# A vision tower's first two stages: weights prepared without element-wise loads, pixel rows laid at every eighth partition

## The chip, the cores and the metric

The kernel runs on one core of one Trainium2 chip. The metric is the device time of one execution in microseconds (us); the kernel before takes 3578.59 us, the median of three runs.

## The reference, cut to what matters

```python
# x [64,3,224,224]; patches of 16 x 16, so 14 x 14 = 196 an image, each 768 long
patches = x.reshape(B,3,14,16,14,16).transpose(0,2,4,1,3,5).reshape(B,196,768)
h = einsum('bnd,de->bne', patches, W_embed) + b_embed + pos_embed      # [64,196,256]
h = concatenate([cls_tok, h], axis=1)                                  # 197 rows an image
h = h + attention(layernorm(h))  # qkv = x @ W_qkv.T + b_qkv; softmax_kernel(q), (k) with proj_mat
                                 # proj = einsum('bhnd,fd->bhnf', data, proj_mat) * 16 ** -0.25
                                 # out @ W_proj.T + b_proj
h = h + moe_ffn(layernorm(h))    # 32 experts, top 2, capacity 946 rows, gelu
```

## The kernel before, in words

Five stages follow one another, each a block that begins when every engine is through with the one before: `prepare`, `embed`, `attend`, `experts`, `finish`. The change touches the first two alone.

`prepare` (lines 174 to 311) loads and turns the weights. SP's queue issues w_qkv, w_proj, b1, gate_w, b_proj, gate_b; then 512 biases one to a partition (L211), the class token (L212), two rows of v biases, and the 64 x 16 projection turned element by element, once for each of 8 heads (L218); then it stores the class rows (L222). TensorE turns w_qkv, w_proj and b1 after one wait for all eight first loads (L252). ScalarE rounds each to its high half, VectorE takes the low half, so that a product of three matmuls (`three`, L114) has full precision. ScalarE's queue has by then issued the pixels of group 0 (L272, eight loads) and w_embed (L273).

`embed` (lines 314 to 498) goes over 64 images in 8 groups of 8. A group's pixels lie in `raw[p]`, p = group mod 2: [112 partitions, 3 channels, 3584], where partition b * 14 + ph holds patch row ph of image b. So one image is one load of 588 KB into 14 neighbouring partitions, 42 runs of 14336 bytes (`load`, L357). For each of 14 patch columns w ("units"), GpSimd (for w = 6 and 13 VectorE) gathers the unit's pixels into `patch` (L349), TensorE turns it in six pieces (L419), ScalarE and VectorE split it (L455, L472), TensorE forms 18 products (L116 to L118) and VectorE adds bias and position into `h_out` (L477), 14 partitions an image. When a group is done SP stores each image's 196 rows to `h_rows` (L378). SP's own order is: bias and eight copies of the positions (L361, L363), pixels of group 1, seven fills of the slot table (L368) and four of sum rows (L370), and then for every group g from 2 on: wait until the last unit of group g - 2 has been gathered, issue the eight loads of group g (L359), wait for its sums, issue the eight stores of group g - 2. VectorE adds the bias to the positions (L466) after the low half of w_embed (L464) and before its first unit.

Of the kernel before, what the change touches and what calls it, by code (L numbers as in the profile page):

```python
# [37 lines left out]
GROUP = 8  # L38
GP = GROUP * GRID
# [81 lines left out]
def tower_kernel(nc, x, cls_tok, w_embed, b_embed, pos_embed, w_qkv, b_qkv, w_proj, b_proj,  # L121
# [8 lines left out]
    with ExitStack() as ctx:  # L130
# [6 lines left out]
        with ExitStack() as attn_ctx:  # L137
# [12 lines left out]
            with ExitStack() as embed_ctx:  # L150

                early = dict(
                    empty=embed_ctx.enter_context(nc.sbuf_tensor("empty", [128, EMPTY_SLOTS, ENTRY], U32)),
                    zero_rows=embed_ctx.enter_context(nc.sbuf_tensor("zero_rows", [SP, 2, D], F32)),
                    raw0=embed_ctx.enter_context(nc.sbuf_tensor("raw0", [GP, CHANNELS, PATCH * SIDE], F32)),
                    we_raw=embed_ctx.enter_context(nc.sbuf_tensor("we_raw", [128, PCH, D], F32)),
                    raw0_loaded=embed_ctx.enter_context(nc.semaphore("raw_loaded0")),
                    we_loaded=embed_ctx.enter_context(nc.semaphore("we_loaded")))
                prepare(nc, keep, early, x, w_embed, w_qkv, b_qkv, w_proj, b_proj, proj_mat, gate_w, gate_b, b1,
                        cls_tok, h_rows)  # L160
                embed(nc, keep, early, x, b_embed, pos_embed, h_rows, slot_table, sum_rows)
# [12 lines left out]
def prepare(nc, keep, early, x, w_embed, w_qkv, b_qkv, w_proj, b_proj, proj_mat, gate_w, gate_b, b1,  # L174
            cls_tok, h_rows):
    ident, b1_cols = keep["ident"], keep["b1_cols"]
    QCH = 3 * D // 128
    with ExitStack() as ctx:
        def sb(name, shape, dt):
# [5 lines left out]
        wqkv_raw = sb("wqkv_raw", [128, QCH, D], F32)  # L185
        wp_raw = sb("wp_raw", [128, KCH, D], F32)
        pb_raw = sb("pb_raw", [128, 512], F32)
        bv_raw, bv_hi = sb("bv_raw", [BR, D], F32), sb("bv_hi", [BR, D], F32R)
        b1_raw = sb("b1_raw", [EXPERTS, HIDDEN], F32)
        cls_sb = sb("cls_sb", [IMAGES + 1, D], F32)  # L190
        empty_f = sb("empty_f", [128, ENTRY], F32)
        empty, zero_rows = early["empty"], early["zero_rows"]
        ps = [ctx.enter_context(nc.psum_tensor(f"prep_ps{i}", [128, 512], F32)) for i in range(5)]
        w_loaded, pb_zeroed, pb_loaded, cls_loaded, stored = (
            sem("w_loaded"), sem("pb_zeroed"), sem("pb_loaded"), sem("cls_loaded"), sem("prep_stored"))
        ident_zeroed, ident_ready, small = sem("ident_zeroed"), sem("ident_ready"), sem("small_step")
        turned, hi_ready, lo_ready, empty_ready, pool_step = (
            sem("turned"), sem("prep_hi"), sem("prep_lo"), sem("empty_ready"), sem("prep_pool_step"))
        block = ctx.enter_context(nc.Block())

        @block.sync
        def _(sp):
            sp.dma_start(wqkv_raw[:, :, :], w_qkv.rearrange("(m p) k -> p m k", p=128)).then_inc(w_loaded, 16)
            sp.dma_start(wp_raw[:, :, :], w_proj.rearrange("(m p) k -> p m k", p=128)).then_inc(w_loaded, 16)
            sp.dma_start(b1_raw[:, :], b1).then_inc(w_loaded, 16)
            sp.dma_start(keep["gw"][:, :, :], gate_w.rearrange("(k p) e -> p k e", p=128)).then_inc(w_loaded, 16)
            sp.dma_start(keep["bp"][:, :], b_proj.partition_broadcast(128)).then_inc(w_loaded, 16)
            for t in range(2):
                sp.dma_start(keep["gb"][:, t, :], gate_b.partition_broadcast(128)).then_inc(w_loaded, 16)
            with nc.allow_non_contiguous_dma(reason="512 biases, one a partition"):  # L210
                sp.dma_start(keep["bqk"][:, :], b_qkv[0:512].rearrange("(m p) -> p m", p=128)).then_inc(w_loaded, 16)  # L211
            sp.dma_start(cls_sb[:, :], cls_tok[0, 0, :].partition_broadcast(IMAGES + 1)).then_inc(cls_loaded, 16)  # L212
            sp.wait_ge(pb_zeroed, 2)
            for r in (0, BR - 1):
                sp.dma_start(bv_raw[r:r + 1, :], b_qkv[2 * D:3 * D].partition_broadcast(1)).then_inc(pb_loaded, 16)
            with nc.allow_non_contiguous_dma(reason="64 x 16 projection, transposed, once a head"):
                for h in range(128 // HEAD):
                    sp.dma_start(pb_raw[h * HEAD:(h + 1) * HEAD, h * FEATS:(h + 1) * FEATS],  # L218
                                 proj_mat.rearrange("f d -> d f")).then_inc(pb_loaded, 16)
            sp.wait_ge(cls_loaded, 16)  # L220

            sp.dma_start(h_rows.rearrange("(i n) d -> i n d", n=TOKENS)[:, 0, :], cls_sb[:, :]).then_inc(stored, 16)  # L222
            sp.wait_ge(stored, 16)

        @block.gpsimd
        def _(pool):
            link = linker(pool, pool_step, 0)
            pool.memset(pb_raw[:, :], 0.0).then_inc(pb_zeroed, 1)
            pool.memset(bv_raw[:, :], 0.0).then_inc(pb_zeroed, 1)
            pool.memset(ident[:, :], 0.0).then_inc(ident_zeroed, 1)  # L230
            pool.wait_ge(ident_zeroed, 1)
            pool.affine_select(out=ident[:, :], in_=ident[:, :], compare_op=ALU.not_equal, fill=1.0,
                               base=0, pattern=[[-1, 128]], channel_multiplier=1).then_inc(ident_ready, 1)
            pool.iota(keep["expert_no"][:, :], pattern=[[1, EXPERTS]], base=0, channel_multiplier=0,
# [15 lines left out]
        def _(pe):  # L250
            pe.wait_ge(ident_ready, 1)
            pe.wait_ge(w_loaded, 16 * 8)  # L252

            for k in range(KCH):
                for m in range(QCH):
                    n = k * QCH + m
                    pe.transpose(ps[n // 4][:, n % 4 * 128:n % 4 * 128 + 128],
                                 wqkv_raw[:, m, k * 128:(k + 1) * 128], ident[:, :])
            for k in range(KCH):
                for m in range(KCH):  # L260
                    n = k * KCH + m
                    last = pe.transpose(ps[3][:, n * 128:n * 128 + 128],
                                        wp_raw[:, m, k * 128:(k + 1) * 128], ident[:, :])
            for c in range(FCH):
                last = pe.transpose(ps[4][:, c * EXPERTS:(c + 1) * EXPERTS], b1_raw[:, c * 128:(c + 1) * 128],
                                    ident[0:EXPERTS, 0:EXPERTS])
            last.then_inc(turned, 1)

        @block.scalar
        def _(act):  # L270
            for b in range(GROUP):
                act.dma_start(early["raw0"][b * GRID:(b + 1) * GRID, :, :], images_in(x, 0, b)).then_inc(early["raw0_loaded"], 16)  # L272
            act.dma_start(early["we_raw"][:, :, :], w_embed.rearrange("(j p) e -> p j e", p=128)).then_inc(early["we_loaded"], 16)  # L273
            act.wait_ge(turned, 1)
            for i in range(3):
                act.activation(keep["wqkv_hi"][:, :, :].rearrange("p k m -> p (k m)")[:, i * 512:(i + 1) * 512],
                               ps[i][:, :], ACT.Copy).then_inc(hi_ready, 1)
            act.activation(keep["wp_hi"][:, :, :].rearrange("p k m -> p (k m)"), ps[3][:, :], ACT.Copy).then_inc(hi_ready, 1)
            act.activation(b1_cols[:, :, :], ps[4][:, 0:FCH * EXPERTS].rearrange("p (c e) -> p e c", e=EXPERTS),
                           ACT.Copy).then_inc(hi_ready, 1)  # L280
            act.wait_ge(pb_loaded, 16 * 10)
            act.activation(bv_hi[:, :], bv_raw[:, :], ACT.Copy).then_inc(hi_ready, 1)

            act.activation(keep["pb_hi"][:, :], pb_raw[:, :], ACT.Copy, scale=float(HEAD) ** -0.25).then_inc(hi_ready, 1)
            act.wait_ge(hi_ready, 7)

        @block.vector
        def _(dve):

            dve.memset(empty_f[:, :], 0.0).then_inc(lo_ready, 1)  # L290
            dve.wait_ge(lo_ready, 1)
            dve.memset(empty_f[:, 0:1], float(ROWS + SLOTS)).then_inc(lo_ready, 1)
            dve.wait_ge(lo_ready, 2)
            dve.tensor_copy(empty[:, :, :], empty_f[:, :].unsqueeze(1).to_broadcast([128, EMPTY_SLOTS, ENTRY])).then_inc(empty_ready, 1)
            dve.wait_ge(empty_ready, 1)
            for i in range(4):
                dve.wait_ge(hi_ready, i + 1)
                hi = keep["wqkv_hi"] if i < 3 else keep["wp_hi"]
                lo = keep["wqkv_lo"] if i < 3 else keep["wp_lo"]
                at = slice(i % 3 * 512, i % 3 * 512 + 512)  # L300
                dve.tensor_tensor(lo[:, :, :].rearrange("p k m -> p (k m)")[:, at], ps[i][:, :],
                                  hi[:, :, :].bitcast(F32).rearrange("p k m -> p (k m)")[:, at],
                                  ALU.subtract).then_inc(lo_ready, 1)
            dve.wait_ge(hi_ready, 7)
            dve.scalar_tensor_tensor(keep["pb_lo"][:, :], pb_raw[:, :], float(HEAD) ** -0.25,
                                     keep["pb_hi"][:, :].bitcast(F32), ALU.mult, ALU.subtract).then_inc(lo_ready, 1)

            dve.tensor_copy(keep["bv"][0:BR - 1, :], bv_hi[0:BR - 1, :].bitcast(F32))
# [1198 lines left out]
```

## Time and profile before

| | us |
|---|---|
| median of 3 runs (lowest, highest) | 3578.59 (3577.77, 3582.66) |
| span of the profiled execution | 3592.5 |
| prepare, in the profiled execution | 0 to 70.0 |
| embed | 70.0 to 468.0 |
| attend, experts and finish | 468.0 to 3592.5 |

Durations below are of that one profiled execution, whose span is 13.9 us (0.4%) above the median. A stage's end is where the next stage's first instruction or DMA issue starts. In the profile PE is TensorE (matmul), PEld its weight loads, DVE VectorE, ACT ScalarE, POOL GpSimd, SPq and ACTq the instruction streams that issue DMAs; "DMA share" is the mean busy share of the core's 16 DMA engines.

### The profile page before, as it was taken

The page shows a single profiled execution, that of the slowest core. Times are in us where ns is not written, and L with a number is a line of the kernel's source. Part 1 is how long each engine was busy: PE and PEld are TensorE (multiplying, and loading weights), DVE is VectorE, ACT ScalarE, POOL GpSimd, SP SyncE. Part 2 cuts the span into 40 slices and gives each one's busy share as a digit, 9 for nine tenths or more (in the row PEclk, how much of TensorE's full clock was granted, in tenths as well). Part 3 has the DMA queues.
Part 4 walks back from the last instruction along what each step waited for, and adds up shares of the span by engine and source line. Part 5 has one row for each costly group of instructions (what it writes and reads, how often), then busy time and mean ns, then how long its engine had stood idle before and what let it go on. Part 6 is the DMA issues. An engine that isn't in the chain of part 4 may idle for free. (4 is left out here: it accounts for less than half of the span.)

```text
span 3592.5 us, 72918 instructions
## 1 busy us (share of the span) xinstructions
PE 3238.9 (90%) x23896; PEld 2974.8 (83%) x23896; DVE 2186.3 (61%) x4797; ACT 1519.6 (42%) x2779; POOL 1554.7 (43%) x2555
## 2 busy tenths in 40 slices
PE   0888979999999999999998699999999999999993
PEld 0888968888888888888887598889999898898993
DVE  0443457777777777777776355555555555555551
ACT  0222245555555555555554334444434344444431
POOL 0122213444444444444444455555555555555551
PEclk9998989999999999999999799999999999999997
DMA  8888511111111111111110334444444344444445
GB/s 107 126 143 144 114 41 39 37 33 37 37 37 37 32 37 37 37 35 35 37 37 29 84 89 92 92 95 90 86 85 88 82 92 93 92 92 85 84 82 156
DMA packets 230933, 261.07 MB, mean 73 GB/s; under 512 B 84060, under 2 KB 210156, under 8 KB 226920
## 3 DMA queue, kind: packets, MB, share of 16 engines
q1 hardware_dynamic: 123144, 190.43, 21.9%
q0 software_dynamic: 106496, 64.25, 11.2%
q10 hardware_dynamic: 1232, 5.60, 1.2%
q8 instruction: 35, 0.57, 0.1%
q14 instruction: 26, 0.21, 0.0%
HBM read 185.54 MB, written 87.38 MB: 76 GB/s over the span
## 5 line engine op out<-in xcount | busy, mean ns | idle before, releaser
L1257 POOL DMA_INDIRECT sum_rows<-y_sb,target x256 | 481.4, 1880 | 475.3 <-ACT y_sb L1357 342.2
L116 PE MATMUL y_ps<-w_hi,he_hi 128*119 128x256 f32 x2048 | 586.6, 286 | 0.0
L117 PE MATMUL y_ps<-w_lo,he_hi 128*119 128x256 f32 x2048 | 581.8, 284 | 0.0
L118 PE MATMUL y_ps<-w_hi,he_lo 128*119 128x256 f32 x2048 | 579.7, 283 | 0.0
L1248 POOL DMA_INDIRECT xe<-x_rows,source x256 | 340.1, 1329 | 254.4 <-issue 223.0
L1349 ACT ACTIVATE act_out<-u_ps,b_col 128x476 f32<-128x476 f32 x512 | 336.2, 657 | 263.9 <-DVE he_lo L1424 158.5
L116 PE MATMUL u_ps<-xe_hi,w_hi 128*128 128x476 f32 x1024 | 387.2, 378 | 0.0
L118 PE MATMUL u_ps<-xe_hi,w_lo 128*128 128x476 f32 x1024 | 387.0, 378 | 0.0
L117 PE MATMUL u_ps<-xe_lo,w_hi 128*128 128x476 f32 x1024 | 385.7, 377 | 0.0
L116 PEld LDWEIGHTS y_ps<-w_hi,he_hi 128*119 128x119 f32 x2048 | 377.7, 184 | 0.9
L117 PEld LDWEIGHTS y_ps<-w_lo,he_hi 128*119 128x119 f32 x2048 | 377.3, 184 | 1.0
L118 PEld LDWEIGHTS y_ps<-w_hi,he_lo 128*119 128x119 f32 x2048 | 377.3, 184 | 0.0
L1432 DVE TENSOR_TENSOR y_bias<-y_ps,b_row 119x512 f32<-119x512 f32 x128 | 88.6, 692 | 456.6 <-PE y_ps L118 456.4
L1424 DVE TENSOR_TENSOR he_lo<-act_out,he_hi 128x476 fp32r<-128x476 f32 x512 | 335.1, 654 | 17.6
L1001 DVE TENSOR_REDUCE fmax<-f_ps 99x16 f32<-99x1024 f32 x256 | 311.7, 1218 | 37.8 <-PE f_ps L118 37.1
L913 ACT ACTIVATE feat<-feat,feat_eps 99x1024 f32<-99x1024 f32 x256 | 292.8, 1144 | 62.0 <-DVE feat L1009 62.0
L1009 DVE TENSOR_TENSOR feat<-f_ps,fmax 99x1024 f32<-99x1024 f32 x256 | 310.4, 1213 | 6.9
L705 POOL DMA_INDIRECT slot_table<-entry,slot x256 | 256.1, 1001 | 124.3 <-issue 64.7
L1422 DVE CAST he_hi<-act_out 128x476 fp32r<-128x476 f32 x512 | 237.2, 463 | 51.8 <-ACT act_out L1349 51.3
L778 PEld LDWEIGHTS bank_b<-v_flat,feat 99*128 99x128 f32 (+1 forms) x2048 | 248.6, 192 | 8.3 <-ACT feat L913 1.6
L778 PE MATMUL bank_b<-v_flat,feat 99*128 99x64 f32 (+1 forms) x2048 | 252.8, 271 | 0.8 <-ACT v_flat L937 0.8
L1357 ACT ACTIVATE y_sb<-y_bias,weight 119x256 f32<-119x256 f32 x256 | 116.2, 505 | 322.5 <-DVE y_bias L1432 322.5
(192 smaller groups left out, 7715.4 us busy)
## 6 DMA issues: line engine op xcount, KB each, us to landing
w_raw<-in_L_ffn_w_dram SPq DMA_DIRECT2D x64, 1024.0 KB, 7.5
raw<-in_x_dram SPq DMA_DIRECT2D x56, 588.0 KB
h_in<-h_rows SPq DMA_DIRECT2D x64, 198.0 KB
res<-h_rows SPq DMA_DIRECT2D x64, 198.0 KB
out_dram<-sum_rows SPq DMA_DIRECT2D x4, 3152.0 KB, 26.4
h_rows<-h_out SPq DMA_DIRECT2D x64, 196.0 KB
sum_rows<-res SPq DMA_DIRECT2D x64, 99.0 KB
x_rows<-x SPq DMA_DIRECT2D x64, 99.0 KB
```

The source lines that it names most:

```text
L116: pe.matmul(out, w_hi, x_hi, start=start, stop=False)
L117: pe.matmul(out, w_hi, x_lo, start=False, stop=False)
L118: return pe.matmul(out, w_lo, x_hi, start=False, stop=stop)
L705: pool.indirect_dma_start(slot_table, bass.IndirectOffsetOnAxis(slot[at.par][0:n, j:j + 1], 0), entry[at.par][0:n, j, :], None, bounds_che ...
L778: last = pe.matmul(bank_b[:, j * KV_MOVED:(j + 1) * KV_MOVED], feat[t][0:n, 2 * j:2 * j + 2, :].rearrange("p h f -> p (h f)"), v_flat[0:n, ...
L913: act.activation(f, f, ACT.Exp, bias=feat_eps[0:TA, :]).then_inc(exp_done, 1)
L1001: dve.tensor_reduce(fmax[u % 2][:, :], f_view(u), AX_X, ALU.max).then_inc(feat_maxed, 1)
L1009: dve.tensor_tensor(feat[u][:, :, :], f_view(u), fmax[u % 2][:, :].unsqueeze(2).to_broadcast([TA, HEADS, FEATS]), ALU.subtract).then_inc(f ...
L1248: pool.indirect_dma_start(xe[:, j, :], None, x2_rows, bass.IndirectOffsetOnAxis(source[:, j:j + 1], 0))\
L1257: pool.indirect_dma_start(sum_rows, bass.IndirectOffsetOnAxis(target[p][:, j:j + 1], 0), y_sb[:, j, :], None, compute_op=ALU.add).then_inc ...
L1349: act.activation(act_out[i % 4][:, :], u_ps[i % 4][:, 0:HALF], ACT.Gelu, bias=b1_col[p][:, i % FCH:i % FCH + 1]).then_inc(gelu_done, 1)
L1424: dve.tensor_tensor(he_lo[:, half, c, :], act_out[i % 4][:, :], he_hi[:, half, c, :].bitcast(F32), ALU.subtract).then_inc(he_ready, 1)
```

## The change

In `prepare` the biases are loaded as four rows of 128 and the projection as its 64 rows of 16, both turned on TensorE, the latter copied to eight heads by VectorE before and masked by a 0/1 tile (`own_head`) after; every wait is on the load that is needed. Loads of the first stage are reordered, and bias, positions and the pixels of group 1 move into it, the pixels issued by SP behind the class rows' store and not waited for. Partition ph * 8 + b instead of b * 14 + ph holds patch row ph of image b, in pixels, positions and stores, and the images of a group are taken in the order 0, 4, 1, 5, 2, 6, 3, 7. VectorE adds bias and positions after the low half of unit 1. The memory and names for these (`early`) are widened.

```diff
+SPREAD = (0, 4, 1, 5, 2, 6, 3, 7)
+def load_images(eng, raw, x, g, loaded):
+    for b in SPREAD:
+        eng.dma_start(raw[b:GP:GROUP, :, :], images_in(x, g, b)).then_inc(loaded, 16)
 # prepare, SP
-            (w_qkv, w_proj, b1, gate_w, b_proj, gate_b x2: all w_loaded)
-                sp.dma_start(keep["bqk"][:, :], b_qkv[0:512].rearrange("(m p) -> p m", p=128)).then_inc(w_loaded, 16)
-            sp.dma_start(cls_sb ...) ; (bv_raw x2)
-                for h in range(128 // HEAD):
-                    sp.dma_start(pb_raw[h * HEAD:(h + 1) * HEAD, h * FEATS:(h + 1) * FEATS],
-                                 proj_mat.rearrange("f d -> d f")).then_inc(pb_loaded, 16)
+            sp.dma_start(pm_raw[:, :], proj_mat).then_inc(pm_loaded, 16)
+            sp.dma_start(bqk_raw[:, :], b_qkv[0:2 * D].rearrange("(m p) -> m p", p=128)).then_inc(bqk_loaded, 16)
+            (w_qkv: qkv_loaded; w_proj: wp_loaded; b1: b1_loaded; cls_sb: cls_loaded; bv_raw x2: bv_loaded)
+            sp.dma_start(early["be"][:, :], b_embed.partition_broadcast(GP)).then_inc(early["pos_loaded"], 16)
+            for b in SPREAD:
+                sp.dma_start(early["pos_b"][b:GP:GROUP, :, :],
+                             pos_embed[0].rearrange("(ph pw) e -> ph pw e", pw=GRID)).then_inc(early["pos_loaded"], 16)
+            (gate_w, b_proj, gate_b x2: consts_loaded)
             sp.wait_ge(cls_loaded, 16)
             sp.dma_start(h_rows.rearrange("(i n) d -> i n d", n=TOKENS)[:, 0, :], cls_sb[:, :]).then_inc(stored, 16)
+            load_images(sp, early["raw"][1], x, 1, early["raw_loaded"][1])
+            sp.wait_ge(consts_loaded, 16 * 4)
             sp.wait_ge(stored, 16)
 # prepare, GpSimd: own_head, one memset and two affine_select of 128x8
 # prepare, TensorE
-            pe.wait_ge(w_loaded, 16 * 8)
+            pe.wait_ge(bqk_loaded, 16)
+            pe.transpose(bqk_ps[:, 0:4], bqk_raw[:, :], ident[0:4, 0:4]).then_inc(bqk_turned, 1)
+            pe.wait_ge(pm_widened, 1)
+            pe.transpose(pm_ps[:, 0:FEATS], pm_wide[:, :, :].rearrange("f h d -> f (h d)"), ident[0:FEATS, 0:FEATS])
+            pe.wait_ge(qkv_loaded, 16)   # and wp_loaded, b1_loaded ahead of theirs
 # prepare, ScalarE
-            (group 0's eight loads, then we_raw)
+            act.dma_start(early["we_raw"][:, :, :], w_embed.rearrange("(j p) e -> p j e", p=128))
+            load_images(act, early["raw"][0], x, 0, early["raw_loaded"][0])
+            (bqk copied from bqk_ps; pb_hi from pb_f; bv_hi; then wqkv_hi x3, wp_hi, b1_cols, each after its own turn)
 # prepare, VectorE
+            dve.tensor_copy(pm_wide[:, :, :], pm_raw[:, :].unsqueeze(1).to_broadcast([FEATS, COPIES, HEAD]))
+            dve.scalar_tensor_tensor(pb_f[:, :, :], pm_ps ..., float(HEAD) ** -0.25, own_head ..., ALU.mult, ALU.mult)
+            (pb_lo, bv and one_rows before the four low halves instead of after)
 # embed, SP
-            sp.dma_start(be[:, :], ...) ; 8 x pos_b ; load(1, 1)
-                for b in range(GROUP):
+                for b in SPREAD:
                     sp.dma_start(dst.rearrange("(ph pw) e -> ph pw e", pw=GRID),
-                                 h_out[p][b * GRID:(b + 1) * GRID, :, :]).then_inc(h_stored[p], 16)
+                                 h_out[p][b:GP:GROUP, :, :]).then_inc(h_stored[p], 16)
-                    load(it * 2 + p, p)
+                    load_images(sp, raw[p], x, it * 2 + p, raw_loaded[p])
 # embed, VectorE: the addition to pos_b (L465 to L468) becomes positions(), called in group 0:
                     if w < GRID:
                         low(base + w, w)
+                    if w == 1 and isinstance(g, int) and g == 0:
+                        positions()
```

## Rows read from the trace of the kernel before

**Rows 1.** The page: what the DMA engines moved in 40 slices of 89.8 us.
```profile
GB/s 107 126 143 144 114 41 39 37 33 37 37 37 37 32 37 37 37 35 35 37 37 29 84 89 92 92 95 90 86 85 88 82 92 93 92 92 85 84 82 156
```
**Rows 2.** Waits, 92 to 468 us: who for whom, us in total, times, longest.
```profile
POOL patch L349 <- DMA raw<-in_x_dram: 93.2, 6, 22.1
PE xt_ps L419 <- POOL patch L349: 28.9, 5, 9.5
```
**Rows 3.** Readers of h_ps: ns min/median/max, first and last start.
```profile
L477 DVE TENSOR_TENSOR h_out<-h_ps,pos_b x112: 423/425/426, 97.0 to 455.9; 112x256 f32<-112x256 f32 x112
```
**Rows 4.** Timeline of DVE and POOL: start us, us, instruction, [idle before, releaser].
```profile
97.01 0.42 DVE L477 TENSOR_TENSOR h_out<-h_ps,pos_b 112x256 f32<-112x256 f32 x1 [3.29 <-PE h_ps L118]
...
372.41 0.42 DVE L477 TENSOR_TENSOR h_out<-h_ps,pos_b 112x256 f32<-112x256 f32 x1 [1.70 <-PE h_ps L118]
...
377.23 0.42 DVE L477 TENSOR_TENSOR h_out<-h_ps,pos_b 112x256 f32<-112x256 f32 x1 [1.77 <-PE h_ps L118]
...
411.57 0.42 DVE L477 TENSOR_TENSOR h_out<-h_ps,pos_b 112x256 f32<-112x256 f32 x1 [1.69 <-PE h_ps L118]
```
**Rows 5.** Stretches, PE alone: length, PE busy, granted clock, DMA share, GB/s.
```profile
80.00:130.00 50.00, 36.99 (x312) 1.00 0.90 108
185.00:192.00 7.00, 0.00 (x0) 0.52 0.91 244
```
**Rows 6.** DMA, 2124 to 2134 us, w_raw's load into 128 partitions: GB/s by 0.25 us.
```profile
GB/s 115 131 98 127 16 37 176 143 164 180 246 336 389 385 389 385 385 381 398 329 312 255 248 173 103 205 138 86 156 123 33 0 0 101 98 131 139 21 34 34
```
**Rows 7.** Timeline of SP's stream, and GpSimd's first gather of group 4.
```profile
4.47 24.29 SPq L211 DMA_DIRECT2D bqk<-in_L_attn_b_qkv_dram  x1
...
49.49 13.36 SPq L218 DMA_DIRECT2D pb_raw<-in_L_attn_proj_mat_dram  x8
62.89 0.85 SPq L222 DMA_DIRECT2D h_rows<-cls_sb  x1
...
101.98 32.16 SPq L370 DMA_DIRECT2D sum_rows<-zero_rows  x4
...
229.72 4.23 SPq L359 DMA_DIRECT2D raw<-in_x_dram  x8
...
281.46 1.60 POOL L349 COPY patch<-raw 112x768 f32<-112x768 f32 x2 [17.56 <-DMA raw<-in_x_dram]
```
**Rows 8.** DMA in 40 to 80 us: GB/s by 1 us, packets.
```profile
GB/s 183 44 185 30 170 45 76 154 126 89 66 150 6 84 194 183 253 310 100 5 5 6 6 6 59 10 0 0 0 0 4 128 114 213 158 86 143 129 121 210
DMA packets 10929, 3.85 MB, mean 96 GB/s; under 512 B 9483, under 2 KB 10700, under 8 KB 10768
```
**Rows 9.** SP's waits, 60 to 470 us.
```profile
SPq L178 <- PEq L178: 3.8, 1, 3.8
SPq L178 <- DMA h_rows<-cls_sb: 2.2, 1, 2.2
```
**Rows 10.** Timeline, the end of prepare and the start of embed.
```profile
60.14 2.79 PE L257 MATMUL prep_ps<-ident,wqkv_raw 128*128 128x128 f32 x12 [60.14 <-DMA bqk<-in_L_attn_b_qkv_dram]
...
69.34 0.14 DVE L310 MEMSET one_rows<- 33x99 f32 x1
69.98 1.49 ACT L448 ACTIVATE we_hi<-we_raw 128x1536 fp32r<-128x1536 f32 x1 [2.05 <-PEq L178]
...
71.50 1.76 DVE L464 TENSOR_TENSOR we_lo<-we_raw,we_hi 128x1536 fp32r<-128x1536 f32 x1 [2.02 <-ACT we_hi L448]
...
88.17 3.89 DVE L466 TENSOR_TENSOR pos_b<-pos_b,be 112x3584 f32<-112x3584 f32 x1 [14.92 <-DMA pos_b<-in_L_tok_pos_embed_dram]
92.10 1.62 DVE L472 TENSOR_TENSOR xt_lo<-xt_ps,xt_hi 128x672 fp32r<-128x672 f32 x2
93.01 0.26 PEld L116 LDWEIGHTS h_ps<-we_hi,xt_hi 128*112 128x112 f32 x1 [18.66 <-DVE xt_lo L472]
```
**Rows 11.** Timeline, the last stores and the first load of attend.
```profile
456.39 7.92 SPq L378 DMA_DIRECT2D h_rows<-h_out  x8
468.02 0.33 SPq L618 DMA_DIRECT2D h_in<-h_rows  x1
```

More of the change, by code:

```diff
@@ L154, in tower_kernel @@
                     zero_rows=embed_ctx.enter_context(nc.sbuf_tensor("zero_rows", [SP, 2, D], F32)),
-                    raw0=embed_ctx.enter_context(nc.sbuf_tensor("raw0", [GP, CHANNELS, PATCH * SIDE], F32)),
+                    raw=[embed_ctx.enter_context(nc.sbuf_tensor(f"raw{p}", [GP, CHANNELS, PATCH * SIDE], F32)) for p in range(2)],
+                    pos_b=embed_ctx.enter_context(nc.sbuf_tensor("pos_b", [GP, GRID, D], F32)),
+                    be=embed_ctx.enter_context(nc.sbuf_tensor("be", [GP, D], F32)),
                     we_raw=embed_ctx.enter_context(nc.sbuf_tensor("we_raw", [128, PCH, D], F32)),
-                    raw0_loaded=embed_ctx.enter_context(nc.semaphore("raw_loaded0")),
+                    raw_loaded=[embed_ctx.enter_context(nc.semaphore(f"raw_loaded{p}")) for p in range(2)],
+                    pos_loaded=embed_ctx.enter_context(nc.semaphore("pos_loaded")),
                     we_loaded=embed_ctx.enter_context(nc.semaphore("we_loaded")))
-                prepare(nc, keep, early, x, w_embed, w_qkv, b_qkv, w_proj, b_proj, proj_mat, gate_w, gate_b, b1,
-                        cls_tok, h_rows)
-                embed(nc, keep, early, x, b_embed, pos_embed, h_rows, slot_table, sum_rows)
+                prepare(nc, keep, early, x, w_embed, b_embed, pos_embed, w_qkv, b_qkv, w_proj, b_proj, proj_mat, gate_w,
+                        gate_b, b1, cls_tok, h_rows)
+                embed(nc, keep, early, x, h_rows, slot_table, sum_rows)
             attend(nc, keep, h_rows, sum_rows, x2_rows, slot_table)
@@ L171, in images_in, with prepare, sb @@
     return image.rearrange("a c (ph py) w -> (a ph) c (py w)", py=PATCH)
-def prepare(nc, keep, early, x, w_embed, w_qkv, b_qkv, w_proj, b_proj, proj_mat, gate_w, gate_b, b1,
-            cls_tok, h_rows):
+def load_images(eng, raw, x, g, loaded):
+    for b in SPREAD:
+        eng.dma_start(raw[b:GP:GROUP, :, :], images_in(x, g, b)).then_inc(loaded, 16)
+def prepare(nc, keep, early, x, w_embed, b_embed, pos_embed, w_qkv, b_qkv, w_proj, b_proj, proj_mat, gate_w,
+            gate_b, b1, cls_tok, h_rows):
     ident, b1_cols = keep["ident"], keep["b1_cols"]
     QCH = 3 * D // 128
+    COPIES = 128 // HEAD
     with ExitStack() as ctx:
-        def sb(name, shape, dt):
+        def sb(name, shape, dt=F32):
             return ctx.enter_context(nc.sbuf_tensor(name, shape, dt))
@@ L193, in prepare @@
[L193 to L198, printed above, removed]
+        wqkv_raw = sb("wqkv_raw", [128, QCH, D])
@@ new lines, in prepare @@
+        qkv_ps = [ctx.enter_context(nc.psum_tensor(f"qkv_ps{i}", [128, 512], F32)) for i in range(3)]
+        wp_ps, b1_ps, bqk_ps, pm_ps = (ctx.enter_context(nc.psum_tensor(n, [128, 512], F32))
+                                       for n in ("wp_ps", "b1_ps", "bqk_ps", "pm_ps"))
+        pm_loaded, bqk_loaded, qkv_loaded, wp_loaded, b1_loaded, bv_loaded, cls_loaded, stored, consts_loaded = (
+            sem(n) for n in ("pm_loaded", "bqk_loaded", "qkv_loaded", "wp_loaded", "b1_loaded", "bv_loaded",
+                             "cls_loaded", "prep_stored", "consts_loaded"))
@@ new lines, in prepare @@
+        bv_zeroed, ident_zeroed, ident_ready, own_step, own_ready, small = (
+            sem(n) for n in ("bv_zeroed", "ident_zeroed", "ident_ready", "own_step", "own_ready", "small_step"))
+        pm_widened, pm_turned, pb_ready, bqk_turned, qkv_turned, wp_turned, b1_turned = (
+            sem(n) for n in ("pm_widened", "pm_turned", "pb_ready", "bqk_turned", "qkv_turned", "wp_turned", "b1_turned"))
+        hi_ready, pb_hi_ready, bv_hi_ready, copied, lo_ready, empty_step, empty_ready, pool_step = (
+            sem(n) for n in ("prep_hi", "pb_hi_ready", "bv_hi_ready", "prep_copied", "prep_lo", "empty_step",
+                             "empty_ready", "prep_pool_step"))
@@ L202, in _ @@
         def _(sp):
[L203 to L207, printed above, removed]
@@ L208, in _ @@
-            for t in range(2):
-                sp.dma_start(keep["gb"][:, t, :], gate_b.partition_broadcast(128)).then_inc(w_loaded, 16)
-            with nc.allow_non_contiguous_dma(reason="512 biases, one a partition"):
-                sp.dma_start(keep["bqk"][:, :], b_qkv[0:512].rearrange("(m p) -> p m", p=128)).then_inc(w_loaded, 16)
[L212 to L215, printed above, removed]
@@ new lines, in _ @@
+            sp.dma_start(wqkv_raw[:, :, :], w_qkv.rearrange("(m p) k -> p m k", p=128)).then_inc(qkv_loaded, 16)
+            sp.dma_start(wp_raw[:, :, :], w_proj.rearrange("(m p) k -> p m k", p=128)).then_inc(wp_loaded, 16)
+            sp.dma_start(b1_raw[:, :], b1).then_inc(b1_loaded, 16)
+            sp.dma_start(cls_sb[:, :], cls_tok[0, 0, :].partition_broadcast(IMAGES + 1)).then_inc(cls_loaded, 16)
+            sp.wait_ge(bv_zeroed, 1)
+            for r in (0, BR - 1):
+                sp.dma_start(bv_raw[r:r + 1, :], b_qkv[2 * D:3 * D].partition_broadcast(1)).then_inc(bv_loaded, 16)
@@ L275, in _ @@
+            act.wait_ge(bqk_turned, 1)
+            act.activation(keep["bqk"][:, :], bqk_ps[:, 0:4], ACT.Copy).then_inc(copied, 1)
+            act.wait_ge(pb_ready, 1)
+            act.activation(keep["pb_hi"][:, :], pb_f[:, :, :].rearrange("p h f -> p (h f)"), ACT.Copy).then_inc(pb_hi_ready, 1)
+            act.wait_ge(bv_loaded, 16 * 2)
+            act.activation(bv_hi[:, :], bv_raw[:, :], ACT.Copy).then_inc(bv_hi_ready, 1)
             for i in range(3):
+                act.wait_ge(qkv_turned, i + 1)
@@ L282, in _ @@
-            act.activation(bv_hi[:, :], bv_raw[:, :], ACT.Copy).then_inc(hi_ready, 1)
-            act.activation(keep["pb_hi"][:, :], pb_raw[:, :], ACT.Copy, scale=float(HEAD) ** -0.25).then_inc(hi_ready, 1)
-            act.wait_ge(hi_ready, 7)
+                               qkv_ps[i][:, :], ACT.Copy).then_inc(hi_ready, 1)
+            act.wait_ge(wp_turned, 1)
+            act.activation(keep["wp_hi"][:, :, :].rearrange("p k m -> p (k m)"), wp_ps[:, :], ACT.Copy).then_inc(hi_ready, 1)
+            act.wait_ge(b1_turned, 1)
@@ L287, in _ @@
+            act.activation(b1_cols[:, :, :], b1_ps[:, 0:FCH * EXPERTS].rearrange("p (c e) -> p e c", e=EXPERTS),
+                           ACT.Copy).then_inc(copied, 1)
+            act.wait_ge(copied, 2)
         @block.vector
         def _(dve):
[L290 to L293, printed above, removed]
+            dve.memset(empty_f[:, :], 0.0).then_inc(empty_step, 1)
@@ L325, in embed @@
         we_hi, we_lo = sb("we_hi", [128, PCH, D], F32R), sb("we_lo", [128, PCH, D], F32R)
-        pos_b = sb("pos_b", [GP, GRID, D], F32)
-        be = sb("be", [GP, D], F32)
-        raw = [early["raw0"], sb("raw1", [GP, CHANNELS, PATCH * SIDE], F32)]
+        raw, pos_b, be = early["raw"], early["pos_b"], early["be"]
         patch = [sb(f"patch{r}", [GP, PCH * 128], F32) for r in range(2)]
@@ L356, in _ @@
         def _(sp):
-            def load(g, p):
-                for b in range(GROUP):
-                    sp.dma_start(raw[p][b * GRID:(b + 1) * GRID, :, :], images_in(x, g, b)).then_inc(raw_loaded[p], 16)
-            sp.dma_start(be[:, :], b_embed.partition_broadcast(GP)).then_inc(pos_loaded, 16)
-            for b in range(GROUP):
-                sp.dma_start(pos_b[b * GRID:(b + 1) * GRID, :, :],
-                             pos_embed[0].rearrange("(ph pw) e -> ph pw e", pw=GRID)).then_inc(pos_loaded, 16)
-            load(1, 1)
             for q in range(EMPTY_PARTS):
@@ L464, in _, with positions @@
             dve.tensor_tensor(we_lo[:, :, :], we_raw[:, :, :], we_hi[:, :, :].bitcast(F32), ALU.subtract).then_inc(w_ready, 1)
-            dve.wait_ge(pos_loaded, 16 * (1 + GROUP))
-            dve.tensor_tensor(pos_b[:, :, :], pos_b[:, :, :], be[:, :].unsqueeze(1).to_broadcast([GP, GRID, D]),
-                              ALU.add).then_inc(pos_ready, 1)
-            dve.wait_ge(pos_ready, 1)
+            def positions():
+                dve.wait_ge(pos_loaded, 16 * (1 + GROUP))
+                dve.tensor_tensor(pos_b[:, :, :], pos_b[:, :, :], be[:, :].unsqueeze(1).to_broadcast([GP, GRID, D]),
+                                  ALU.add).then_inc(pos_ready, 1)
+                dve.wait_ge(pos_ready, 1)
             def low(n, w):
```

89 lines of the change are left out of this document (55 added, 34 removed).

## The prediction

> **What bounds the kernel now.** I read the page's slices first. The first five of them, all of prepare and embed, move 107 to 144 GB/s and the sixth falls to 41 [rows 1]: the two stages the change touches are the ones in which transfers weigh. Next the waits of embed: GpSimd's gathering waited 93.2 us for pixels, and TensorE stood still behind it [rows 2]. Those 28.9 us of TensorE are less than the 93.2, since GpSimd is ahead and since the units after a stop run at the lower granted clock. So I measure the stage by VectorE's adds, one a unit, 112 in all: the first starts at 97.0, the last at 455.9, which is 358.9 us [rows 3].
>
> What would that be with the pixels always there? Group 6 runs without a stop, though its pixels came barely in time. Its first add is at 377.23, its last at 411.57, 34.34 us; from the last add of group 5 to its own first there are 4.82 us (372.41 to 377.23) [rows 4]. A group then costs 39.16 us, and eight of them from first add to last 8 x 39.16 - 4.82 = 308.5 us. The other 50.4 us are pixels that came late, with the colder clock behind them.
>
> Why late: the load of group 4 is issued at 229.72 and used at 281.46, 51.7 us, after a wait of 17.56 [rows 7]. In a stretch that holds loads and nothing else the core moves 108 GB/s with the DMA engines 0.90 busy [rows 5]; 4.82 MB of a group then take 45 us. With the engines as busy, w_raw's load into 128 partitions reaches 385 [rows 6] and a stretch that is mostly stores, out of 14 neighbouring partitions, 244 [rows 5]. So neither the engines nor the memory is what holds at 108; it is the writing into 14 neighbouring partitions.
>
> **The change, part by part.**
>
> *Placement at every eighth partition.* A group needs its load (4.82 MB) and a store (1.61 MB) within its 39.16 us of compute: 6.43 MB / 39.16 us = 164 GB/s is the point from which all 50.4 us go. The trace shows no strided load. Its bounds are 108 (as now: nothing gained) and 385 (128 partitions). The neighbours of a partition seem to share something, and one image no longer has any; nearest in size are the stores' 244 with the same 14 runs of 14336 bytes. I take 210, somewhat below, for writes have been the slower side. Then a group is 31 us of transfers, under 39. Gain 50.4; bounds 0 and 50.4, as compute is next. What is then late is nothing on SP: its wait for the last gather of group g - 2 leaves one group of time. The fills of slot table and sum rows, behind which SP stood to 134.14 before it issued group 2 [rows 7], now have group 1's pixels gone ahead of them and are through before group 0's last gather.
>
> In the Trainium skill, "SBUF — State Buffer", section "Door 1: The DMA port swizzle", 16 ports serve four neighbours and the four 32 above them, each at about 27 GB/s: 14 neighbours meet four ports, 109 GB/s, and the 108 of the trace agrees. By that rule a stride of eight meets eight ports, 218 GB/s, which no row shows. The section "Can I just issue two DMAs to hit both halves?" speaks against the order 0, 4, 1, 5: two transfers are said not to join their ports (plus 6%). By it the rate ends at 218 and not 385: no difference to the sum of embed, and 19 us in prepare's 8.85 MB.
>
> *Prepare.* Nothing was computed there before 60.14 us, when the last of eight loads, the one of 512 single values, had landed [rows 10]. SP's stream lay 24.29 us in issuing it, and 13.36 in the eight turned projections (8192 values) [rows 7]; while these drained, seven slices of 1 us moved about 6 GB/s and four nothing [rows 8]. The stage ended at 69.98: the class rows' store was waited for to 65.9, then 3.8 us for the others [rows 9], where VectorE's last write ended at 69.48 [rows 10]. Afterwards TensorE's, ScalarE's and VectorE's 10 us (60.14 to 69.98), and the few additions (two transposes, a copy, a mask multiplication, three small GpSimd instructions, under 1 us each like their neighbours), lie beneath transfers still running. What ends the stage is the class rows' store and the four constants, which SP has behind 3.24 MB of its own: w_qkv 0.79, w_proj 0.26, b1 0.13, class rows and their store 0.13, bias 0.11, positions 1.61, constants 0.20, the rest small. ACT's queue holds w_embed 0.79 and pixels 4.82. Both have to be in before group 0 starts: 8.85 MB. At 210 GB/s this is 42 us, plus 2 until the first bytes flow and 0.7 for the change of stage: 45 instead of 70.0, a gain of 25. With 385 GB/s it is 26 (gain 44). If group 1's 4.82 MB, issued behind them and not waited for, take their full share, it is 68 (gain 2). I keep 45, since they come last in SP's queue.
>
> *Start of embed.* From the stage's start, 69.98: high half of w_embed to 71.47, low half to 73.26 [rows 10]. Then VectorE waited for the positions and added to them to 92.06; low half of the unit from 92.10, product from 93.01, add at 97.01 [rows 4, 10]. Without the positions the chain is 73.3 + 4.91 = 78.2, or 8.2 us after the start instead of 27.0: gain 18.8. The addition (3.89 us) still stands before the first add, behind unit 1's low half. What queues behind it on VectorE is the first add, by about 2 us, and the low half of unit 2; TensorE meanwhile has its turn of unit 2 and product 1, over 3 us at the cold clock. I count it as hidden; uncovered it costs 2 to 4. The copies of the positions land in prepare, before SP's constants.
>
> *Stores.* The last stores to the next stage take 11.6 us [rows 11], mostly issuing. Between -3 (they spread as well) and +1; I take 0. Later stages read the same rows of the same memory and are unchanged.
>
> *Sum*: 25 + 18.8 + 50.4 = 94.2. The profiled execution would go from 3592.5 to 3498. Its span is 13.9 above the median of runs, 0.4%; I take the difference over as it is: 3578.6 - 94.2 = 3484.4 us. Own range: 3578.6 - (44 + 18.8 + 50.4 + 3) = 3462, and with the positions uncovered and 15 less in prepare, 3503.
>
> **The rivals.**
>
> *A: the placement does nothing.* A run of 14336 bytes goes into one partition; if the writing of one such long run is slow in itself, at 7.7 GB/s an engine (108 / 14), where the runs lie is indifferent. For: all loads at 108 have such runs, and w_raw's are shorter. Against: the stores have the same runs at 244 [rows 5]. Then DMA remains the bound, and only what it no longer carries comes off: 7 us at 6 GB/s, 4 empty, and up to 6 for the 512 values. Gain 11 to 17: 3564.
>
> *B: crowding in the first stage.* Group 1's pixels share the engines with group 0's; prepare and group 0 wait for all 13.7 MB. At 210 GB/s this is 68; gain 2 + 18.8 + 50.4 = 71: 3507. For: both queues are then full, and SP stood 24 us behind a full queue [rows 7]. Against: ACT's pixels are ahead. The Trainium skill, "DMA: Bandwidth & Descriptors", section "Issuing engines are not separate DMA queues", says that queues of different engines interleave on the same 16 DMA engines, which makes this case the one to fear.
>
> *C: slower.* If what writes share repeats with the partition number's remainder by eight, all 14 partitions of an image meet at one place where neighbours met eight. The rate at most halves, 54 GB/s; 38.5 MB of pixels take 713 us where they take 357 at 108: some 350 slower, about 3930. It decides below 105 GB/s or so, where the 11 to 17 us of A are eaten up. Against: neighbours would be the good placement, and they are the slow one [rows 5, 6].
>
> **How the numbers follow.** Main case 0.68, A 0.13, B 0.15, C 0.04. The range 3462 to 3518 holds the main case and B; A and C, 0.17, are left out. About 0.2% (7 us) is what a measurement can tell from no change. Main case and B are faster beyond it, A (15 us) in most of its width; C is slower: faster 0.94, same 0.02, slower 0.04.
>
> **What would show it.** In a stretch of loads alone GB/s over 200 at a DMA share near 0.9, and embed's adds 39.2 us a group without a wait for raw beyond the first; if they wait at 108 GB/s, it is A. The first gather near 45 us; near 68 it is B. The addition to pos_b between unit 1's low half and the first add, with no idle TensorE over 2 us around it. The last add near 362. The forecast is wrong if prepare ends after 60 us, if a load of eight images takes over 39 us, or if the stages behind embed change their 3124 us.

## The result: 2.76% faster, two stages 95 us shorter

The changed kernel takes 3472.02 us (median of 4 runs, 3467.3 to 3485.66) against 3578.18 for the kernel before in the same comparison: a ratio of 0.9724, 95% interval 0.9681 to 0.9767. The ratio is the comparison's own estimate and not the quotient of the two medians, which differ by 106.2 us (0.9703). Forecast were 3484 us, within 3462 to 3518.

The page of the changed kernel, the line shown of before in [rows 1]. Its first three slices moved more than any of the first five of before. In the fourth embed's loads come to their end, and most of the fifth is already attend.

```profile
span 3474.7 us, 72922 instructions
GB/s 199 167 168 121 38 40 39 34 38 34 38 36 36 34 38 34 38 33 38 38 34 39 101 97 93 79 89 87 94 96 92 80 92 84 94 96 94 82 82 160
```

The adds of embed, against [rows 3], and VectorE's timeline at the last change of group, against [rows 4]. First and last start are the two numbers behind the durations.

```profile
L518 DVE TENSOR_TENSOR h_out<-h_ps,pos_b x112: 415/425/425, 56.1 to 362.9; 112x256 f32<-112x256 f32 x112
...
323.76 0.42 DVE L518 TENSOR_TENSOR h_out<-h_ps,pos_b 112x256 f32<-112x256 f32 x1 [1.70 <-PE h_ps L119]
325.18 1.62 DVE L513 TENSOR_TENSOR xt_lo<-xt_ps,xt_hi 128x672 fp32r<-128x672 f32 x2 [0.99 <-ACT xt_hi L494]
328.58 0.42 DVE L518 TENSOR_TENSOR h_out<-h_ps,pos_b 112x256 f32<-112x256 f32 x1 [1.78 <-PE h_ps L119]
```

112 adds take 306.8 us from first to last, where [rows 3] has 358.9. The change of group costs 4.82 us (323.76 to 328.58), exactly the step of [rows 4] that had no stop. GpSimd waits for pixels in none of the groups; the wait of 93.2 us in [rows 2] is gone.

Stretches of the changed kernel (length, TensorE busy, granted clock, DMA share, GB/s): prepare, then two in which loads alone are in flight. Against 108 in [rows 5].

```profile
2.00:20.00 18.00, 0.53 (x2) 1.00 0.94 217
...
92.00:104.00 12.00, 12.00 (x109) 1.00 0.89 199
131.00:145.00 14.00, 14.00 (x127) 1.00 0.88 193
```

The same share of busy engines carries 193 to 199 GB/s. One cycle of a group, 120 to 160 us, in slices of 1 us: loads at about 200, then the stores at 344 to 373, then nothing. In the kernel before the DMA engines had no such rest in embed until the last loads had landed (about 422 us).

```profile
DMA  0009897798997986996997988897788850000000
GB/s 0 0 0 201 244 186 172 172 201 201 201 201 186 215 180 158 244 186 143 229 201 158 244 172 186 201 201 172 287 344 358 373 215 0 0 0 0 0 0 0
```

The timeline of SP and of the first stage, against [rows 7] and [rows 10]:

```profile
5.95 18.30 SPq L234 DMA_DIRECT2D pos_b<-in_L_tok_pos_embed_dram  x8
...
34.37 2.82 PE L291 MATMUL qkv_ps<-ident,wqkv_raw 128*128 128x128 f32 x12 [27.56 <-DMA wqkv_raw<-in_L_attn_W_qkv_dram]
36.48 0.35 SPq L242 DMA_DIRECT2D h_rows<-cls_sb  x1
36.88 6.88 SPq L181 DMA_DIRECT2D raw<-in_x_dram  x8
39.84 0.68 DVE L358 TENSOR_TENSOR wp_lo<-wp_ps,wp_hi 128x512 fp32r<-128x512 f32 x1
45.88 1.49 ACT L487 ACTIVATE we_hi<-we_raw 128x1536 fp32r<-128x1536 f32 x1 [6.43 <-PEq L189]
47.40 1.76 DVE L503 TENSOR_TENSOR we_lo<-we_raw,we_hi 128x1536 fp32r<-128x1536 f32 x1 [6.87 <-ACT we_hi L487]
52.16 3.88 DVE L507 TENSOR_TENSOR pos_b<-pos_b,be 112x3584 f32<-112x3584 f32 x1
```

The first stage ends at 45.9 instead of 70.0, its arithmetic at 40.5; the first add is at 56.1 instead of 97.0; attend's first load is at 372.7 instead of 468.0 [rows 11]. That is 95.3 us. The two profiled spans differ by 117.8: the other 22.5 lie in stages with unchanged code, 19.4 of them in experts. This difference is looked into below.

### The profile page after: what moved, and what is told of

The parts are those of the page before. It is cut to its first block and busy times, and to the rows that moved or that the text cites. A ratio compares the mean times of both kernels' runs of the same rounds, so it can differ in the third digit from the quotient of the medians.

```text
span 3474.7 us, 72922 instructions
## 1 busy us (share of the span) xinstructions
PE 3201.7 (92%) x23898; PEld 2940.0 (85%) x23898; DVE 2184.3 (63%) x4799; ACT 1517.6 (44%) x2780; POOL 1553.1 (45%) x2557
## 3 DMA queue, kind: packets, MB, share of 16 engines
q0 software_dynamic: 106496, 64.25, 11.5%
## 5 line engine op out<-in xcount | busy, mean ns | idle before, releaser
L118 PE MATMUL u_ps<-xe_lo,w_hi 128*128 128x476 f32 x1024 | 385.0, 376 | 0.0
L117 PEld LDWEIGHTS y_ps<-w_hi,he_hi 128*119 128x119 f32 x2048 | 372.9, 182 | 0.9
```

The source lines that it names most:

```text
L117: pe.matmul(out, w_hi, x_hi, start=start, stop=False)
L118: pe.matmul(out, w_hi, x_lo, start=False, stop=False)
```

## The experiments

Since the later stages scatter, each run is read from its trace's first two stages, and its median stands beside. "Stage 1" is where embed's first instruction or issue starts, "end" attend's first load, "experts" from the first issue of its entries to the issue of the output copy.

| run | median us | ratio (interval) | stage 1 | adds | end | experts |
|---|---|---|---|---|---|---|
| before | 3578.2 | | 70.0 | 97.0 to 455.9 | 468.0 | 1557.4 |
| before again | 3582.3 | 0.9992 (0.996 to 1.002) | 69.7 | 96.0 to 461.9 | 474.6 | 1540.8 |
| changed | 3472.0 | 0.9724 (0.968 to 0.977) | 45.9 | 56.1 to 362.9 | 372.7 | 1538.0 |
| changed again | 3487.8 | 0.9727 (0.968 to 0.977) | 46.9 | 57.1 to 363.9 | 373.7 | 1543.3 |
| rows in neighbours | 3556.1 | 0.9926 (0.988 to 0.997) | 76.0 | 86.2 to 427.7 | 439.7 | 1548.4 |
| placement only | 3494.7 | 0.9736 (0.970 to 0.977) | 47.2 | 66.7 to 376.1 | 385.9 | 1549.9 |
| order 0 to 7 | 3480.7 | 0.9701 (0.967 to 0.974) | 47.6 | 57.8 to 364.6 | 375.7 | 1538.4 |
| every second | 3484.4 | 0.9702 (0.967 to 0.974) | 53.6 | 63.8 to 371.1 | 382.1 | 1540.7 |
| single values | 3501.2 | 0.9760 (0.972 to 0.980) | 58.4 | 68.6 to 375.5 | 385.0 | 1553.1 |
| group 1 later | 3481.3 | 0.9712 (0.967 to 0.975) | 45.6 | 55.8 to 363.2 | 372.9 | 1541.1 |
| reordered | 3473.4 | 0.9684 (0.965 to 0.972) | 37.8 | 48.4 to 355.2 | 364.9 | 1546.5 |
| positions first | 3486.9 | 0.9731 (0.969 to 0.978) | 45.9 | 58.8 to 367.3 | 377.0 | 1543.2 |

Ratios are to runs of the kernel before on the same chip. The first four experiments (rows in neighbours to every second) shared one chip (before there: 3586.4), the next four (changed again, single values, group 1 later, reordered) another (3588.6), the last two (before again, positions first) a third (3586.3).

**The placement undone, all else kept.**

```diff
-SPREAD = (0, 4, 1, 5, 2, 6, 3, 7)
+SPREAD = (0, 1, 2, 3, 4, 5, 6, 7)
-    raw[b:GP:GROUP], pos_b[b:GP:GROUP], h_out[p][b:GP:GROUP]
+    raw[b * GRID:(b + 1) * GRID], ...
```

> The changed kernel with the placement alone undone: an image's rows in 14 neighbouring partitions again, images in the order 0 to 7; weights, early loads and positions as changed. My theory (writing into neighbours is what held at 108 GB/s): loads alone fall back to about 108 GB/s, embed waits for pixels in most groups, and the whole is bound by transfers as before; only the 11 to 17 us of single values and of the empty gap stay won: about 3562 us. Rival (the early loads and the weights did most of it, the placement little): GB/s stay near 200 and the time within 20 us of the changed kernel, under 3492.

The time is 3556.1, the loads alone run at 109 GB/s, and GpSimd again waits for pixels in seven groups:

```profile
84.00:100.00 16.00, 16.00 (x143) 1.00 0.93 109
...
POOL patch L398 <- DMA raw<-in_x_dram: 95.0, 7, 23.2
```

My theory on the rate holds, the rival falls. The gain does not fit: 28.3 us are won in the first two stages, where 11 to 17 were expected (by medians 3586.4 to 3556.1, 30.3). The first stage is even longer than before (76.0 against 70.0), since it now carries the positions too at the slow rate; but the first add comes 10.8 us earlier, and from first to last add it is 341.5 us instead of 358.9. So even with the slow placement the rest of the change (its early loads most likely, they were not taken apart) takes 17.4 us off the groups, a gain that I had put down to the placement alone. The two changes overlap: 28.3 and the 82.2 of the next run are more than the 95.3 of both together.

**The placement alone.** In the kernel before, the eight-fold step and the order 0, 4, 1, 5, 2, 6, 3, 7 at its four places, nothing else.

> The kernel before with the placement and the order 0, 4, 1, 5, 2, 6, 3, 7 alone (pixels, positions, stores). Theory: loads alone near 200 GB/s; from group 2 on no wait for pixels, 39.2 us a group, 45 to 50 us less there; prepare still has the single values in front but its other transfers drain sooner, 10 to 20 less: about 3515 us (3500 to 3530). Rival (placement does little by itself): 3565 or more.

3494.7 us: better than the 3515 expected, and out of the stated 3500 to 3530. The groups came as said (309.4 us from first to last add). The miss is in the first stage: it ended at 47.2, 22.8 us earlier than before and 1.3 us behind the changed kernel, with the 512 biases and the turned projections still in it. SP's stream shows why:

```profile
4.83 0.43 SPq L212 DMA_DIRECT2D bqk<-in_L_attn_b_qkv_dram  x1
5.31 15.58 SPq L213 DMA_DIRECT2D cls_sb<-in_cls_tok_dram  x1
...
27.39 13.46 SPq L219 DMA_DIRECT2D pb_raw<-in_L_attn_proj_mat_dram  x8
...
57.60 3.89 DVE L467 TENSOR_TENSOR pos_b<-pos_b,be 112x3584 f32<-112x3584 f32 x1 [7.10 <-DMA pos_b<-in_L_tok_pos_embed_dram]
```

The issue of the biases takes 0.43 us, where it took 24.29 in [rows 7]. But the class token's, right behind it, takes 15.58. Before, the two took 24.29 and 20.07 us. So the wait for room in the queue has moved by one instruction and become shorter, from 44.4 us to 16.0, since what is ahead drains faster beside the spread pixels. That the biases have no part in it is not shown: the changed kernel without them issues the class token in 0.70 us, and the run with single values (below), with the same spread pixels but the 512 biases put back in front of it, in 20.95:

```profile
3.68 0.70 SPq L228 DMA_DIRECT2D cls_sb<-in_cls_tok_dram  x1
...
3.68 0.73 SPq L230 DMA_DIRECT2D bqk_again<-in_L_attn_b_qkv_dram  x1
4.45 20.95 SPq L231 DMA_DIRECT2D cls_sb<-in_cls_tok_dram  x1
```

With the placement alone TensorE still begins on the weights at 37.94, when the biases are there (60.14 before), and between 36 and 48 us the DMA engines move next to nothing. Of the 95.3 us the placement alone brings 82.2; what it leaves out is mainly the wait for the positions before the first add (19.5 us from the stage's start to the first add, 10.2 in the changed kernel).

**The order of the images undone.** `SPREAD = (0, 1, 2, 3, 4, 5, 6, 7)`, every eighth partition kept.

> The changed kernel with the images of a group taken in the order 0 to 7, still at every eighth partition. Theory: one image alone already reaches the 190 to 200 GB/s that the changed kernel shows, so the order adds nothing: end of embed within 4 us of 372.7. Rival (the two images in flight must lie on different places, which the order 0, 4, 1, 5 gives): loads alone fall below 160 GB/s, groups wait for pixels, embed ends 15 us later or more.

The end is 375.7, 3.0 after the first profile of the changed kernel and 2.0 after the second: inside the 4 us, and the rival falls. Loads alone: 184 and 182 GB/s in two stretches against 199 and 193 (191 and 199 in the second profile). So the order adds some 7% of rate, where the theory had none, and nothing to the groups, which do not wait at 182 either. Of the 3.0 us, 1.7 lie in the first stage and 1.3 behind the last add.

**Every second partition.** `raw[b // 2 * 28 + b % 2 : ... + 27 : 2]`, order 0 to 7.

> The changed kernel with an image's rows at every second partition (images 2k and 2k+1 interleaved in a block of 28), order 0 to 7. If what neighbours share is a place of four partitions, every second partition leaves two rows to a place, as every eighth does: about 180 to 200 GB/s and an end of embed within 5 us of 372.7. If places are groups of eight neighbours, four rows meet in one: about 108 to 130 GB/s, groups wait, embed ends 30 us later or more.

Between what was said: the end is 382.1, 9.4 later, but no group waits for pixels, and loads run at 186 GB/s (99 to 113 us), not at 108 to 130.

```profile
99.00:113.00 14.00, 13.76 (x122) 1.00 0.90 186
```

Of the 9.4 us, 7.7 are lost in the first stage, where positions, pixels and weights meet (180 GB/s between 8 and 28 us, where the changed kernel has 199; stage 1 ends at 53.6), and most of the rest behind the last add. Against the run with the same order of images and every eighth partition, the first stage is 6.0 us longer. What slows 14 neighbours is then shared by few of them, and a step of two partitions already lifts it in a stretch of loads. A place of eight neighbours is excluded: it would have given 108 to 130. The Trainium skill, "SBUF — State Buffer", "Door 1: The DMA port swizzle", puts four neighbours and the four 32 above them on one port of about 27 GB/s: then both a step of two and one of eight put two of 14 rows on most ports, and neighbours four. The measured 108, 186 and 184 agree with that. They do not prove it: places of two neighbours, with nothing shared at a distance, would also set the steps of two and eight alike and the neighbours at half the rate or a little over. Which partitions 32 or 64 apart share something was not tried.

**The changed kernel again, three variants beside it.**

> The changed kernel itself, to have its stages from a second execution beside the next three on the same chip, and to see how far stages with the same code differ. Expected: first stage ends within 1 us of 45.9, embed within 2 us of 372.7. The experts' stage (issue of its first entries to issue of the output copy) took 1557 us before and 1538 after with the same instructions. If that is a chance of the execution, it lands anywhere from 1535 to 1557; if it belongs to the changed program, near 1538.

Stage 1 at 46.9, end at 373.7, experts 1543.3: the stages the change touches repeat within 1 us, the experts' moves by 5 with the same program. This run is the control of the next three.

Single values put back, into tiles that nobody reads:

```diff
+sp.dma_start(bqk_again[:, :], b_qkv[0:512].rearrange("(m p) -> p m", p=128))
+for h in range(8): sp.dma_start(pb_again[h*16:(h+1)*16, h*64:(h+1)*64], proj_mat.rearrange("f d -> d f"))
+sp.wait_ge(again_loaded, 16 * 9)
```

> The changed kernel with the element-wise loads put back beside the new ones, into tiles that nobody reads (512 biases one to a partition, eight turned copies of the projection), in their old places in SP's order, waited for at the end of the first stage. Theory from the run with placement alone (first stage 47.2 against 45.9): they cost little under the pixels, but their 8700 packets come on top of the rest, 4 to 12 us later end of the first stage and of embed. Rival (weights by themselves were a main gain): 20 us or more.

Stage 1 ends at 58.4, 11.5 after the control, and embed 11.3 later. As expected, at the upper end; the rival of 20 or more falls. Part of the cost is seen directly: while the last of them drain, between 36 and 41 us, the DMA engines move 4 GB/s (5500 packets). With the placement alone the same packets stood in the time that the positions have now: next to nothing moved from 36 to 48 us there, and the positions came after it.

Group 1's pixels at the start of embed instead of at the end of prepare (`load_images(sp, raw[1], x, 1, raw_loaded[1])` moved):

> The changed kernel with group 1's pixels issued first thing in embed by SP, no more at the end of the first stage. SP lies 6.9 us in issuing them (36.9 to 43.8) while the last low half of the weights is ready at 40.5. Theory: the first stage ends near 41, group 1's pixels still land before they are needed (some 40 us later, 25 us of transfer), embed ends 3 to 5 us earlier, about 368. Rival (early issue is what keeps group 1 from waiting): GpSimd waits for raw at group 1, embed ends as late as 372.7 or later.

The first stage ends at 45.6, not 41, and embed 0.8 before the control. My theory fell. SP no longer lies in issuing, but waits as long for the class rows' store to land:

```profile
SPq L244 <- DMA h_rows<-cls_sb: 7.9, 1, 7.9
```

In the changed kernel this wait is 1.6. The issue stood in the shadow of transfers already queued. The rival falls too: group 1 never waits.

W_qkv first on ScalarE's queue, constants and the class rows' store ahead of the positions, group 1 as in the last:

```diff
 # SP: pm, bqk, wp, b1, cls, bv, gw, bp, gb x2; wait cls; store class rows; be, 8 x pos_b; wait consts, stored
 # ACT
+act.dma_start(wqkv_raw[:, :, :], w_qkv.rearrange("(m p) k -> p m k", p=128)).then_inc(qkv_loaded, 16)
 act.dma_start(early["we_raw"][:, :, :], ...)
```

> As the run with group 1 later, and besides: w_qkv goes first on ScalarE's queue, before w_embed and group 0's pixels; SP loads biases, w_proj, b1, class row and the constants, stores the class rows, and only then issues bias and positions, which the first stage does not wait for. Theory (the first stage is as long as the bytes in front of it, 8.85 MB at 200 GB/s, 44 us): without the 1.7 MB of positions in front 7.1 MB are left, 36 us; the weights are done near 15; group 0 starts when its pixels land, 34 to 38; embed ends 7 to 10 us earlier than 372.7, 363 to 366. Rival (the first stage ends with the pixels' and positions' bytes all the same, since positions still share the engines before the first add): no better than the run with group 1 later.

Stage 1 ends at 37.8, embed at 364.9, 8.8 before the control, both inside what was expected, and the rival falls; the weights are done at 24.5 us, not near 15. The time is 3473.4 against 3487.8 on the same chip, of which only those 8.8 are traced. The theory of the bytes in front of the stage gave its length to 2 us. But bytes are no longer all that ends it: SP issues the positions until 36.65 and waits 0.7 us more, while the last constants land at about 36.4. The two limits fall together, and no run tells them apart. TensorE has w_qkv at 6.43 instead of 34.37 us, and the positions still arrive in time (0.26 us of wait):

```profile
6.43 2.82 PE L289 MATMUL qkv_ps<-ident,wqkv_raw 128*128 128x128 f32 x12
...
44.46 3.89 DVE L507 TENSOR_TENSOR pos_b<-pos_b,be 112x3584 f32<-112x3584 f32 x1 [0.26 <-DMA pos_b<-in_L_tok_pos_embed_dram]
```

This version has the lowest ratio of all, 0.9684, though its interval overlaps that of the changed kernel.

**The kernel before again, and the place of the addition.**

> The kernel before itself, profiled a second time. Nine profiles so far have the same instructions in the experts' stage and take 1538 to 1557 us for it; the profile of before is the longest, 1557.4. If the 19 us that the changed kernel's profile had less there are a chance of the execution, this profile falls inside 1538 to 1557, likely below 1557; if they belong to the program, at 1555 to 1560. Prepare and embed: first stage to 70, embed to 468, within 3 us.

Its experts' stage takes 1540.8 us, 16.6 less than in the first profile and in the middle of the others. So most of the 19.4 us (16.6) belong to that execution and not to the program. Its embed ends at 474.6, 6.6 later than the first: more than the 3 expected; two profiles do not tell whether that is the rule where transfers are the bound. Against this profile the first two stages of the changed kernel are 101 to 102 us shorter.

`positions()` moved back ahead of group 0 on VectorE:

> The changed kernel with the addition to the positions back in front of group 0 on VectorE, behind the low half of w_embed, the loads as changed. Theory: 3.9 us stand in front of unit 0's low half and nothing hides them, against about 2 us of the first add now: embed ends 2 to 4 us later than in the changed kernel (372.7 and 373.7 in its two profiles), 375 to 377; the rest of the 18.8 us of the step was waiting for the transfer, which the early load takes away by itself. Rival (the place of the addition was the gain): 10 us later or more.

End at 377.0, inside the 375 to 377. The place of the addition is worth 3 to 4 us; the rest of the step was the transfer.

## Why the prediction was right

*Groups.* The forecast was 308.5 us from first to last add; it is 306.8, the 1.7 less because the first add now waits for the addition to the positions (with the addition back in front it is 308.5, 58.8 to 367.3). The change of group is the same 4.82 us. The step's mechanism (writing into 14 neighbours holds at 108) is shown in both directions: 109 GB/s with the placement undone, 196 and 194 with it alone. That all 50.4 us hang on the placement was too simple: 17.4 us go by the rest of the change at 109 GB/s. The rate was taken as 210 and is 191 to 199, so the sign "over 200" was missed; as 164 are enough, the groups do not hang on it. The 210 was picked below the stores' 244, and that row was no bound of a placement: in slices of 1 us the stores of the kernel before reach 344 too (280 to 281 us, beside the end of a load), and spread ones 344 to 373.

*Prepare.* 45 us were forecast from 8.85 MB at 210 GB/s, 45.9 came. 9.44 MB moved in the first 46 us: group 1's pixels took little of it (about 0.6 MB), so rival B (68 us) did not come about, for the reason given, that they lie last in the queue. The stage ended on what was named, the class rows' store (1.6 us of wait behind the issue of group 1's pixels). That 45 met 45.9 is partly luck: no row showed a strided rate, the mean over the stage came to 205 GB/s with unstrided weights in it, and here the time hangs on the rate (53.6 us at every second partition). The split of the gain is not as told there either: 22.8 of the 24.1 us come with the placement alone, single values and all. These by themselves cost 11.5 us once the positions are in the stage. That the empty and nearly empty slices of [rows 8] are 11 us too is not the same sum: in that run only about 5 us are nearly empty.

*Start of embed.* 8.2 us to the first add and about 2 for the addition: 10.2 came (45.9 to 56.1), a gain of 16.8 instead of 18.8. The addition was counted as hidden for TensorE, and TensorE was busy 11.91 of the 12 us from 50 to 62; placed first it costs 3 to 4 us, as the bound of 2 to 4 said.

*Stores.* From the last add to the next stage 9.8 us instead of 12.1, within -3 to +1.

*Rivals.* A (the long run to one partition is slow in itself) is refuted: the same runs of 14336 bytes go at 199 GB/s. C falls with it.

*The sum.* 94.2 against 95.3 in the first pair of profiles: 24.1 for 25, 16.8 for 18.8, 52.1 for 50.4 and 2.3 for 0, so the misses of the terms, 2.3 us at most, cancel in part. Against the second profile of the kernel before it is 101 to 102. By medians the gain is 106.2 us in the first comparison and 100.8 in the second, by the interval of the ratio 83 to 114; the 7 us that I took for what a measurement can tell were too few. The time of 3472 is 12 below the forecast, inside that scatter. The sign "if the stages behind embed change their 3124 us" did come: 3102.0 in the first profile. It pointed at no step of the sum: 19.4 of the 22.5 us lie in the experts' stage, which had from 1538 to 1557 us in twelve profiles of the same instructions, 1557.4 and 1540.8 for the kernel before alone. What sets its length from one execution to the next was not found.

## What to carry to other kernels

Where a DMA writes few partitions, look at which ones before its size: 14 neighbours took the same 42 runs at 108 GB/s that 14 spaced ones took at 182 to 199, and what was queued beside them got faster too. A long issue in a queue's stream is first of all a sign of what is ahead of it, and the wait can move to the next instruction (24.29 and 20.07 us became 0.43 and 15.58). Once the loads fit under the arithmetic, what is left to win at the start is the order of bytes: what a stage waits for belongs in front, and what it does not wait for behind.

## What the hardware showed unexpectedly

A DMA over spaced partitions takes about twice as long to issue. Eight loads of the same size, each time after SP had waited: the changed kernel, and the changed kernel with the placement alone undone:

```profile
121.62 8.15 SPq L181 DMA_DIRECT2D raw<-in_x_dram  x8
...
341.71 4.01 SPq L181 DMA_DIRECT2D raw<-in_x_dram  x8
```

That is 1.02 us each against 0.50 (0.53 in [rows 7], 4.23 for eight), for every second partition as for every eighth (8.15); the eight stores of a group take 8.1 us against 4.1 as well. SP has 22.5 us of waiting in each group (138.27 to 160.77), which hides it; with less, it would be the next cost.

Beside large runs that started earlier, small ones wait long: w_qkv, 1 KB a run, issued from SP at 2.0 us with 6 KB of its own queue ahead, was there at 34.4, beside ACT's pixels of 14 KB a run, whose issue began at 1.34. Put ahead of the pixels in ACT's queue it was there at 6.4. It need not be the same queue: with the placement alone, issued first from SP at 0.83, together with the first pixels, it landed after 5.4 us. In the kernel before, with the same queues and neighbouring partitions, it took 30.2.
